# A 2D long convolution on one core: GpSimd makes the skip term t of pair j+2 in step j, where it made that of pair j+3

## The chip, the core and the metric

The kernel runs on one core of a Trainium2 chip. The metric is device time in microseconds (us) of one execution, as the median of several runs. Names used below: PE is TensorE (matrix products, into PSUM), DVE is VectorE, ACT is ScalarE, POOL is GpSimd, SP is SyncE, which here only issues DMAs (its queue is SPq in the trace). Each engine runs its own list of instructions in order and waits on semaphores.

## The reference

For an input `x` of shape (2, 128, 256, 256) the reference computes `x + conv(gn(x))`. `gn` is a group norm over groups of 4 channels. `conv` is a bidirectional long convolution along both image axes, with one pair of 256-tap kernels per channel and axis that are made from the parameters of a diagonal state-space model, plus a skip term with a factor `D` per channel:

```python
k_f = jnp.einsum('chm,chn->chmn', kf1, kf2)
y_f = jnp.einsum('bhmn,chmn->bchmn', u_f, k_f)
y = jnp.fft.irfftn(y_f, s=(P1, P2), axes=(-2, -1))[..., :L1, :L2]
y = y + jnp.einsum('bhxy,ch->bchxy', u, D)
...
x = x + _L0_conv_ref(_gn(x), ...)
```

## The kernel before, in words

**Units, pairs, groups, parts.** A unit is 4 channels of one image (1 MB in fp32), so there are 64. A pair is 2 channels of a unit; there are 128, numbered 0 to 127, and a loop index `j` counts them on every engine. Four pairs (both images of one channel group) share one weight tile `W`; 32 such groups. Sixteen channels are a part; there are 8, and the convolution kernels of the next part are made while a part is worked on ("tables").

**What a pair goes through.** The convolution is done as two matrix products with Toeplitz matrices, each with operands split in a high and a low fp16 half.
- SP loads a unit into one of 8 slots of `x_sb` (L331).
- DVE sums it (`sums`, 12 pairs ahead, L950); PE, ACT and POOL make the norm's coefficients of a group of 4 pairs from that (`newton` on POOL, L451 to L467).
- ACT makes the normalized `u_sb` and its high half `xh` (`split`, L650 and L657, 3 pairs ahead). POOL makes the low half `xl` (`low`, L475, one instruction, 3 pairs ahead).
- PE makes the first product of pair `j+1` (L783, 24 matmuls into `z_ps`); it waits for `xl` of the pair and, at each fourth pair, for the group's `W` (L771).
- ACT and DVE take `z_ps` out as `zh` and `zl`; PE makes the second product of pair `j` (L802) into `y_ps`.
- POOL makes `t = x * t_coef0 + t_coef1` (`residual`, L485, two instructions per pair), the skip terms of the pair, into one of 4 slots of `t_sb`. DVE adds the product onto `t` (`results`, L985), and SP stores the unit (L389).

**What sets the order.** The order is written out by hand: each engine's loop over `j` calls these functions with fixed leads. POOL's loop is `newton` (every fourth step), `low(j + 3)`, `residual(j + 3)`, `tables(j)`. SP has one queue for everything. Its loop over units `U` is

```python
if U + 8 < UNITS:
    sp.wait_ge(u_done, 2 * U + 2)
    sp.wait_ge(t_done, 2 * U + 2)
    load_x(U + 8)
if U:
    sp.wait_ge(y_done, 4 * U)
    sp.dma_start(out_v[...], t_sb[:, (U - 1) % 4, :, :]).then_inc(...)
...
if U % 2 == 0 and U and U // 2 + 1 < G:
    sp.wait_ge(s2_done, 4 * U)
    ...
    load_w(U // 2 + 1)
```

so the load of unit `U+8` waits until POOL has made `t` of pair `2U+1`, the last reader of that slot of `x_sb`. The store of unit `U-1` stands behind that load, and at even `U` the load of group `U/2+1`'s `W` (L338, 1032 KB out of `v_rows` in device memory) stands behind both. At `U = 6, 14, 22, ...` four small stores of the next part's rows (`v_rows`, L342) stand between, and the `W` load waits until they have landed (L400).

Of the kernel before, what the change touches and what calls it, by code (L numbers as in the profile page):

```python
# [50 lines left out]
LN2_HI = 0.693359375  # L51
LN2_LO = math.log(2.0) - LN2_HI
SPLIT_LEAD = 3
VAR_LEAD = 4
MEAN_LEAD = 8
STAT_LEAD = 12
# [4 lines left out]
def conv_block(nc, x, D, params, coefs, out):  # L61
# [6 lines left out]
    with ctx:  # L68
# [342 lines left out]
        def _(pool):  # L411
# [30 lines left out]
            def newton(gg):  # L442
                q, k = gg % 2, gg % 4
                m, r = negm[:, q, :], u_coef[:, k, 0, :]
                d = d_bc[:, GC * gg:GC * gg + GC].unsqueeze(1).to_broadcast([P, 2, GC])

                def wide(col):
                    return col.unsqueeze(2).to_broadcast([P, 2, GC])

                pool.wait_ge(ve_done, gg + 1)  # L450
                pool.tensor_tensor(r0[:, q, :], ve[:, q, :], minus_half[:, :], ALU.pow).then_inc(rec_done, 1)  # L451
                pool.wait_ge(rec_done, gg + 1)
                pool.tensor_tensor(nw[:, q, 0:2], r0[:, q, :], r0[:, q, :], ALU.mult).then_inc(nw_done, 1)
                pool.wait_ge(nw_done, gg * 4 + 1)
                pool.tensor_tensor(nw[:, q, 2:4], nw[:, q, 0:2], ve[:, q, :], ALU.mult).then_inc(nw_done, 1)
                pool.wait_ge(nw_done, gg * 4 + 2)
                pool.tensor_scalar(nw[:, q, 4:6], nw[:, q, 2:4], -0.5 * U_SCALE, 1.5 * U_SCALE, ALU.mult, ALU.add
                                   ).then_inc(nw_done, 1)
                pool.wait_ge(nw_done, gg * 4 + 3)
                pool.tensor_tensor(r, nw[:, q, 4:6], r0[:, q, :], ALU.mult).then_inc(nw_done, 1)  # L460
                pool.wait_ge(nw_done, gg * 4 + 4)
                pool.tensor_tensor(u_coef[:, k, 1, :], r, m, ALU.mult).then_inc(coef_done, 1)  # L462
                pool.tensor_tensor(t_coef[:, k, 0, :, :], d, wide(r), ALU.mult).then_inc(coef_done, 1)
                pool.wait_ge(coef_done, gg * 4 + 2)
                pool.tensor_tensor(t_coef[:, k, 1, :, :], t_coef[:, k, 0, :, :], wide(m), ALU.mult).then_inc(coef_done, 1)
                pool.wait_ge(coef_done, gg * 4 + 3)
                pool.tensor_scalar(t_coef[:, k, 0, :, :], t_coef[:, k, 0, :, :], 1.0, None, ALU.add).then_inc(coef_done, 1)  # L467

            def low(n):
                if n >= PAIRS:  # L470
                    return
                pool.wait_ge(xh_done, n + 1)
                if n >= 4:
                    pool.wait_ge(s1_done, n - 3)
                pool.tensor_tensor(xl[:, n % 4], u_sb[:, n % 4], xh[:, n % 4], ALU.subtract).then_inc(xl_done, 1)  # L475

            def residual(n):
                if n >= PAIRS:
                    return
                U, kk, b = n // 2, n // 4 % 4, n // 2 % 2  # L480
                pool.wait_ge(coef_done, 4 * (n // 4) + 4)
                if U >= 4:
                    pool.wait_ge(stored[U % 4], 16 * (U // 4))
                for c in (2 * (n % 2), 2 * (n % 2) + 1):
                    ins = pool.tensor_scalar(t_sb[:, U % 4, c, :], x_sb[:, U % 8, c, :],  # L485
                                             t_coef[:, kk, 0, b, c:c + 1], t_coef[:, kk, 1, b, c:c + 1],
                                             ALU.mult, ALU.add)
                ins.then_inc(t_done, 1)
# [27 lines left out]
            def tables(j):  # L516
                for c, at, r in timetable(j):
                    for i in counted(at["prod"], r):
                        products(c, i)
                    for k in counted(at["a"], r):  # L520
                        part_a(c, k)
                    for k in counted(at["sum"], r):
                        part_sum(c, 1 - k)
                    for i in counted(at["ang"], r):
                        angles(c, i)
                    for i in counted(at["expo"], r):
                        exponents(c, i)
# [11 lines left out]
            residual(0)  # L539
            low(2)  # L540
            residual(1)
            residual(2)
            for j in range(PAIRS):
                if j and j % 4 == 0 and j // 4 + 1 < G:
                    newton(j // 4 + 1)
                low(j + SPLIT_LEAD)
                if j == 0:
                    newton(1)
                residual(j + SPLIT_LEAD)
                tables(j)  # L550

        @block.scalar
        def _(act):
# [89 lines left out]
            def split(n):  # L643
                if n >= PAIRS:
                    return
                kk, b = n // 4 % 4, n // 2 % 2
                act.wait_ge(coef_done, 4 * (n // 4) + 1)
                if n >= 4:
                    act.wait_ge(xl_done, n - 3)
                act.activation(u_sb[:, n % 4],  # L650
                               x_pair(n).rearrange("p c (s q t) -> p (c s) t q", s=2, t=2),
                               ACT.Identity, bias=u_coef[:, kk, 1, b:b + 1], scale=u_coef[:, kk, 0, b:b + 1]
                               ).then_inc(u_done, 1)
                act.wait_ge(u_done, n + 1)
                if n >= 4:
                    act.wait_ge(s1_done, n - 3)
                act.activation(xh[:, n % 4], u_sb[:, n % 4], ACT.Copy).then_inc(xh_done, 1)  # L657

            def z_hi(n):
                if n >= PAIRS:  # L660
                    return
                act.wait_ge(s1_done, n + 1)
                if n >= 2:
                    act.wait_ge(s2_done, 2 * n - 2)
                act.activation(zh[:, n % 2], z_ps[:, n % 2].rearrange("p i (a r t) -> p (i a) t r", a=2, t=2)  # L665
                               [:, :, ::-1, ::-1], ACT.Copy, scale=Z_SCALE).then_inc(zh_done, 1)
# [51 lines left out]
            for j in range(PAIRS):  # L718
                if j and j % 4 == 0 and j // 4 + 1 < G:
                    variance(j // 4 + 1)  # L720
                if j == 1:

                    z_hi(j + 1)
                    split(j + SPLIT_LEAD)
                else:
                    split(j + SPLIT_LEAD)
                    if j == 0:
# [529 lines left out]
```

## Time and profile before

| What | Value |
|---|---|
| Time, median of 3 runs | 737.14 us (737.12 to 737.18) |
| The profiled execution's own time | 737.1 us |
| Its span in the trace | 735.3 us |
| PE busy | 716.1 us (97% of the span) |
| POOL busy | 634.0 us (86%) |
| DVE busy | 594.9 us (81%) |
| ACT busy | 529.6 us (72%) |
| Packets of the one DMA queue | 169.82 MB, 71.3% of 16 DMA engines' span |
| TensorE's granted clock, mean | 0.995 of full speed |

The profiled execution agrees with the median to 0.04 us; 1.8 us of it lie outside the span. The busy shares are averages over the whole run. The first 40 us make the tables of the first part, then the loop begins; a start of an instruction in the trace is counted from the start of the span.

### The profile page before, as it was taken

Reading aid. Unit: us, or ns where it says so; the run is one execution under the profiler, and the core shown is the slowest. Engines: PE = TensorE matmul, PEld = TensorE weight load, DVE = VectorE, ACT = ScalarE, POOL = GpSimd, SP = SyncE. Lnnn points to the kernel's source line nnn. Section 1 sums busy time; section 2 is a strip of 40 time slices with the busy share of each in tenths; the row PEclk is TensorE's granted clock in tenths of the full one; section 3 lists DMA queues with packets and bytes.
Section 4 is the critical chain, followed back from the end, with each engine's and each line's share of the span. In section 5 each row is a group of like instructions: output and inputs, shape, how many; then the busy total and the mean of one; then the engine's idle time right before and its main releaser. Section 6 shows DMA issues by size and latency. Waiting matters only on the chain.

```text
span 735.3 us, 17626 instructions
## 1 busy us (share of the span) xinstructions
PE 716.1 (97%) x6826; PEld 630.4 (86%) x6826; DVE 594.9 (81%) x1037; ACT 529.6 (72%) x669; POOL 634.0 (86%) x779
## 2 busy tenths in 40 slices
PE   4899999999999999999999999999999999999998
PEld 3788888888888888888888888888888888888887
DVE  7987979699977798778987899777997877775545
ACT  6998778766776778766896767777777667676651
POOL 2399999999989998999989999899989987877770
PEclk9899999999999999999999999999999999999999
DMA  8566688976778776877878867788758788655343
GB/s 310 192 158 227 200 267 266 304 232 226 246 247 272 241 240 219 282 241 233 270 247 254 249 217 247 256 250 274 227 196 290 244 260 254 230 154 171 123 135 147
DMA packets 135762, 170.93 MB, mean 232 GB/s; under 512 B 3200, under 2 KB 69760, under 8 KB 135680
## 3 DMA queue, kind: packets, MB, share of 16 engines
q1 hardware_dynamic: 135680, 169.82, 71.3%
q8 instruction: 54, 0.88, 0.5%
q14 instruction: 28, 0.23, 0.1%
HBM read 101.39 MB, written 67.63 MB: 230 GB/s over the span
## 4 chain that ended last, share of the span: by engine, by line
PE 87%; POOL 8%; ACT 2%; issue 2%; DVE 1%; DMA 0%; POOLq 0%
PE y_ps L802 42%; PE z_ps L783 42%; POOL t_sb L485 3%; POOL xl L475 3%; PE gen_ps L853 1%; POOL ang L432 1%; ACT u_sb L564 1%; PE st_ps L763 0%; POOL osc L432 0%; PE p_turn L830 0%; POOL g_a L432 0%; PE z_ps L802 0%; DMA a_in<-in_params 0%; POOL r L451 0%; PE p_kturn L830 0%
## 5 line engine op out<-in xcount | busy, mean ns | idle before, releaser
L783 PE MATMUL z_ps<-W,xh 128*128 128x256 f16 x2048 | 344.3, 273 | 3.0 <-POOL xl L475 2.9
L802 PE MATMUL y_ps<-W,zh 128*128 128x256 f16 x2032 | 342.9, 273 | 0.7 <-DVE t_sb L985 0.7
L475 POOL TENSOR_TENSOR xl<-u_sb,xh 128x1024 f16<-128x1024 f32 x128 | 273.2, 2134 | 33.8 <-ACT xh L657 30.8
L783 PE MATMUL z_ps<-W,xl 128*128 128x256 f16 x1024 | 278.5, 272 | 0.0
L802 PE MATMUL y_ps<-W,zl 128*128 128x256 f16 x1016 | 275.3, 271 | 0.0
L963 DVE SCALAR_TENSOR_TENSOR zl<-z_ps,zh 128x512 f16<-128x512 f32 x256 | 164.5, 684 | 128.0 <-ACT zh L665 127.9
L665 ACT ACTIVATE zh<-z_ps 128x1024 f16<-128x1024 f32 x128 | 130.7, 1021 | 130.5 <-PE z_ps L783 128.5
L783 PEld LDWEIGHTS z_ps<-W,xh 128*128 128x128 f16 x2048 | 198.5, 98 | 29.1 <-POOL xl L475 3.7
L802 PEld LDWEIGHTS y_ps<-W,zh 128*128 128x128 f16 x2032 | 194.8, 96 | 28.7 <-issue 1.2
L485 POOL TENSOR_SCALAR t_sb<-x_sb,t_coef 128x512 f32<-128x512 f32 x256 | 204.0, 806 | 0.0
L985 DVE SCALAR_TENSOR_TENSOR t_sb<-y_ps,y_bc,t_sb 128x512 f32<-128x512 f32 x254 | 177.8, 741 | 0.7 <-PE y_ps L802 0.7
L650 ACT ACTIVATE u_sb<-x_sb,u_coef 128x1024 f32<-128x1024 f32 x128 | 171.0, 1336 | 7.2 <-POOL u_coef L462 7.2
L950 DVE BATCH_NORM_STATS2 bst<-x_sb 128x6 f32<-128x512 f32 x240 | 152.7, 678 | 0.0
L657 ACT ACTIVATE xh<-u_sb 128x1024 f16<-128x1024 f32 x128 | 135.3, 1057 | 4.1
L802 PEld LDWEIGHTS y_ps<-W,zl 128*128 128x128 f16 x1016 | 100.8, 99 | 12.6
L783 PEld LDWEIGHTS z_ps<-W,xl 128*128 128x128 f16 x1024 | 100.6, 98 | 12.4
L451 POOL TENSOR_TENSOR r<-ve,minus_half 128x2 f32<-128x2 f32 x32 | 23.2, 724 | 23.1 <-ACT ve L626 23.1
L626 ACT ACTIVATE ve<-st_ps,eps_gn 128x2 f32<-128x2 f32 x32 | 8.4, 262 | 47.0 <-PE st_ps L763 45.2
L432 POOL TENSOR_TENSOR ang<-turned,steps 128x512 f32<-128x512 f32 (+1 forms) x42 | 37.5, 903 | 0.0
L997 DVE SCALAR_TENSOR_TENSOR osc<-osc,ang 128x512 f32<-128x512 f32 (+1 forms) x21 | 24.6, 1180 | 0.0
L432 POOL TENSOR_TENSOR osc<-osc,ang 128x512 f32<-128x512 f32 (+1 forms) x21 | 22.9, 1092 | 0.0
L992 DVE TENSOR_SCALAR osc<-ang,phase 128x512 f32<-128x512 f32 (+1 forms) x21 | 20.3, 995 | 0.0
(160 smaller groups left out, 369.6 us busy)
## 6 DMA issues: line engine op xcount, KB each, us to landing
x_sb<-in_x SPq DMA_DIRECT2D x64, 1024.0 KB, 6.3
out<-t_sb SPq DMA_DIRECT2D x63, 1024.0 KB, 5.4
W<-v_rows SPq DMA_DIRECT2D x31, 1032.0 KB, 8.2
W<-v_rows SPq DMA_DIRECT2D x8, 129.0 KB, 3.7
g_b<-osc SPq DMA_DIRECT2D x12, 64.0 KB, 4.1
v_rows<-v SPq DMA_DIRECT2D x32, 16.0 KB
out<-t_sb SPq DMA_DIRECT2D x1, 512.0 KB, 2.7
out<-t_sb SPq DMA_DIRECT2D x2, 256.0 KB, 2.3
```

Source lines behind the costliest of these rows:

```text
L432: return pool.tensor_tensor(out, a, b, op)
L475: pool.tensor_tensor(xl[:, n % 4], u_sb[:, n % 4], xh[:, n % 4], ALU.subtract).then_inc(xl_done, 1)
L485: ins = pool.tensor_scalar(t_sb[:, U % 4, c, :], x_sb[:, U % 8, c, :], t_coef[:, kk, 0, b, c:c + 1], t_coef[:, kk, 1, b, c:c + 1], ALU.mul ...
L650: act.activation(u_sb[:, n % 4], x_pair(n).rearrange("p c (s q t) -> p (c s) t q", s=2, t=2), ACT.Identity, bias=u_coef[:, kk, 1, b:b + 1] ...
L657: act.activation(xh[:, n % 4], u_sb[:, n % 4], ACT.Copy).then_inc(xh_done, 1)
L665: act.activation(zh[:, n % 2], z_ps[:, n % 2].rearrange("p i (a r t) -> p (i a) t r", a=2, t=2) [:, :, ::-1, ::-1], ACT.Copy, scale=Z_SCAL ...
L783: ins = pe.matmul(z_ps[:, n % 2, i, L * t:L * t + L], u[:, n % 4, 2 * i + s, t, :], W[:, g % 2, row + half, s:s + L], start=n_mm == 0, sto ...
L802: ins = pe.matmul(second_out(n, i, s), z[:, n % 2, 2 * i + t, s, :], W[:, w, row + half, t:t + L], start=n_mm == 0, stop=n_mm == 5)
L950: dve.bn_stats(bst[:, q, u, c + i, :], x_sb[:, U % 8, c + i, :]).then_inc(bn_done, 1)
L963: ins = dve.scalar_tensor_tensor(zl[:, k, :, s, :], z_v[:, :, 1 - s, ::-1], Z_SCALE, zh[:, k, :, s, :], ALU.mult, ALU.subtract)
L985: dve.scalar_tensor_tensor(t_v, y_v, y_bc[:, ch + i:ch + i + 1], t_v, ALU.mult, ALU.add).then_inc(y_done, 1)
L997: dve.scalar_tensor_tensor(flat(osc, c, i), flat(osc, c, i), MAGIC, flat(ang, c, i) if c else first_angles(i), ALU.subtract, ALU.subtract) ...
```

## The change

In step `j`, POOL makes `t` of pair `j+2` where it made that of pair `j+3`, and ahead of the loop it makes `t` of pairs 0 and 1 where it made those of 0, 1 and 2. Nothing else is edited; the changed file has one line more, so that its line numbers are one higher from L54 on.

```diff
 SPLIT_LEAD = 3
+T_LEAD = 2
...
             residual(0)
             low(2)
             residual(1)
-            residual(2)
             for j in range(PAIRS):
...
                 low(j + SPLIT_LEAD)
                 if j == 0:
                     newton(1)
-                residual(j + SPLIT_LEAD)
+                residual(j + T_LEAD)
                 tables(j)
```

POOL's list where the loop begins, before: the `xl` rows are those of pairs 1, 2 and 3, the first `t_sb` row is pair 0, the `x4` row is pairs 1 and 2, and the last row begins `newton(1)`.

```order
L475 TENSOR_TENSOR xl<-u_sb,xh 128x1024
L485 TENSOR_SCALAR t_sb<-x_sb,t_coef 128x512 x2
L475 TENSOR_TENSOR xl<-u_sb,xh 128x1024
L485 TENSOR_SCALAR t_sb<-x_sb,t_coef 128x512 x4
L475 TENSOR_TENSOR xl<-u_sb,xh 128x1024
L451 TENSOR_TENSOR r<-ve,minus_half 128x2
```

The same place in the changed kernel:

```order
L476 TENSOR_TENSOR xl<-u_sb,xh 128x1024
L486 TENSOR_SCALAR t_sb<-x_sb,t_coef 128x512 x2
L476 TENSOR_TENSOR xl<-u_sb,xh 128x1024
L486 TENSOR_SCALAR t_sb<-x_sb,t_coef 128x512 x2
L476 TENSOR_TENSOR xl<-u_sb,xh 128x1024
L452 TENSOR_TENSOR r<-ve,minus_half 128x2
```

Two `t` instructions have gone from in front of `xl` of pair 3. From there on POOL's list has the same kinds of instructions in the same order, but each place that held `t` of pair n now holds that of pair n-1; the two instructions come back at the very end, behind the last `xl`.

SP's list at `U = 1` and `U = 2`, before, with the semaphores that each DMA waits for:

```order
L331 DMA x_sb<-in_x 128x4x512 [waits t_done,u_done]
L389 DMA out<-t_sb 128x4x512 [waits results_done]
L331 DMA x_sb<-in_x 128x4x512 [waits t_done,u_done]
L389 DMA out<-t_sb 128x4x512 [waits results_done]
L338 DMA W<-v_rows 128x16x258 [waits second_product_done]
```

The same place in the changed kernel:

```order
L332 DMA x_sb<-in_x 128x4x512 [waits t_done,u_done]
L390 DMA out<-t_sb 128x4x512 [waits results_done]
L332 DMA x_sb<-in_x 128x4x512 [waits t_done,u_done]
L390 DMA out<-t_sb 128x4x512 [waits results_done]
L339 DMA W<-v_rows 128x16x258 [waits second_product_done]
```

Nothing moved on SP; what each `t_done` wait stands for now comes one step later in POOL's list.

## Rows read from the trace of the kernel before

**Rows 1.** Waits of PE, whole run: us in total, times, longest us.
```profile
PE z_ps L783 <- POOL xl L475: 2.9, 4, 1.4
```
**Rows 2.** Timeline of PE: first matmuls of first products 5, 8, 9, 11, 12, 16, 48.
```profile
63.65 0.39 PE L783 MATMUL z_ps<-W,xh 128*128 128x256 f16 x2 [1.39 <-POOL xl L475]
...
80.80 0.38 PE L783 MATMUL z_ps<-W,xh 128*128 128x256 f16 x2
...
86.79 0.39 PE L783 MATMUL z_ps<-W,xh 128*128 128x256 f16 x2 [0.43 <-POOL xl L475]
...
98.00 0.39 PE L783 MATMUL z_ps<-W,xh 128*128 128x256 f16 x2 [0.46 <-POOL xl L475]
...
104.67 0.38 PE L783 MATMUL z_ps<-W,xh 128*128 128x256 f16 x2
...
126.09 0.38 PE L783 MATMUL z_ps<-W,xh 128*128 128x256 f16 x2
...
298.89 0.38 PE L783 MATMUL z_ps<-W,xh 128*128 128x256 f16 x2
```
**Rows 3.** Timeline of POOL: t of pairs 2, 5, 6, 10, 14, 46, and xl of 3.
```profile
45.77 1.51 POOL L485 TENSOR_SCALAR t_sb<-x_sb,t_coef 128x512 f32<-128x512 f32 x2
...
47.26 2.13 POOL L475 TENSOR_TENSOR xl<-u_sb,xh 128x1024 f16<-128x1024 f32 x1
...
63.59 1.51 POOL L485 TENSOR_SCALAR t_sb<-x_sb,t_coef 128x512 f32<-128x512 f32 x2
...
68.19 1.55 POOL L485 TENSOR_SCALAR t_sb<-x_sb,t_coef 128x512 f32<-128x512 f32 x2
...
91.00 2.00 POOL L485 TENSOR_SCALAR t_sb<-x_sb,t_coef 128x512 f32<-128x512 f32 x2
...
111.71 1.53 POOL L485 TENSOR_SCALAR t_sb<-x_sb,t_coef 128x512 f32<-128x512 f32 x2
...
281.18 1.66 POOL L485 TENSOR_SCALAR t_sb<-x_sb,t_coef 128x512 f32<-128x512 f32 x2
```
**Rows 4.** Timeline of ACT: the normalized input of pair 4.
```profile
51.49 1.41 ACT L650 ACTIVATE u_sb<-x_sb,u_coef 128x1024 f32<-128x1024 f32 x1 [1.19 <-POOL u_coef L462]
```
**Rows 5.** Timeline of SP: DMAs issued at U = 2, 4 and 6.
```profile
65.17 0.37 SPq L331 DMA_DIRECT2D x_sb<-in_x  x1
...
66.36 0.50 SPq L338 DMA_DIRECT2D W<-v_rows  x1
...
88.31 0.37 SPq L331 DMA_DIRECT2D x_sb<-in_x  x1
88.73 0.53 SPq L389 DMA_DIRECT2D out<-t_sb  x1
89.30 0.51 SPq L338 DMA_DIRECT2D W<-v_rows  x1
...
115.53 1.30 SPq L342 DMA_DIRECT2D v_rows<-v  x4
118.33 0.38 SPq L338 DMA_DIRECT2D W<-v_rows  x1
```
**Rows 6.** DMA issues at 66.36, 89.30, 88.73, 118.33, 133.09: KB, us to landing.
```profile
W<-v_rows SPq DMA_DIRECT2D x1, 1032.0 KB, 13.0
...
W<-v_rows SPq DMA_DIRECT2D x1, 1032.0 KB, 12.1
...
out<-t_sb SPq DMA_DIRECT2D x1, 1024.0 KB, 9.3
...
W<-v_rows SPq DMA_DIRECT2D x1, 1032.0 KB, 5.8
...
g_b<-osc SPq DMA_DIRECT2D x1, 64.0 KB, 4.0
```
**Rows 7.** Windows: us, busy of PE, PEld, DVE, ACT, POOL, granted clock, DMA share, GB/s.
```profile
27.00:28.00 1.00, 0.31 (x21) 0.34 (x25) 0.55 (x2) 1.00 (x1) 0.75 (x4) 0.50 0.06 25
62.00:64.00 2.00, 0.61 (x8) 0.49 (x7) 0.71 (x2) 2.00 (x5) 2.00 (x2) 1.00 0.14 51
```

## The prediction

> **What bounds the kernel now.** I read the chain of work that ended last first. From pair 11 on it is nothing but PE's two products, so from there the end can only move if PE is made to wait. Ahead of that, through the first dozen steps of the loop, the chain runs through POOL instead: `xl`, `t`, the norm's coefficients and the tables follow each other with hardly a gap, and PE waits for them. The list of waits prices that: PE waited 2.9 us in four places for `xl` [rows 1]. The timeline of PE has them at the first products of pairs 5 (1.39 us), 9 (0.43) and 11 (0.46), the rest being pair 7's [rows 2]. So POOL bounds the first dozen pairs, and less work in front of `xl` there is worth something, at most those 2.9 us. Last I read SP's queue, because the change moves what SP waits for: its loads of `W` are not on the chain of before, but two of them turn out to land shortly ahead of their first use.
>
> **What POOL gains.** One pair of `t` leaves the place in front of `xl` of pair 3. That pair is the row at 45.77, and `xl` of pair 3 begins at 47.26 [rows 3], so POOL's list from there on moves 47.26 - 45.77 = 1.49 us forward. At most it is the pair's whole 1.51 us. At least it is 1.19: that is what ACT waited for POOL's coefficients ahead of `u_sb` of pair 4 [rows 4], and ACT can't begin earlier than that, if it should come to hold POOL up. I take 1.49, since `xl` itself was what POOL had queued. Everything in POOL's list behind keeps its order, and the two instructions that come back at the end stand behind the last `xl`, beside PE's last products. The first product of pair 5 loses its wait of 1.39, and PE is then held by POOL alone, 1.49 earlier than before: the first product of pair 8 could begin at 80.80 - 1.49 = 79.31 [rows 2].
>
> **What SP loses.** SP's load of unit `U+8` waits for `t` of pair `2U+1`, and that `t` now stands one place later in POOL's list. At `U = 2` SP waited for `t` of pair 5, which ended at 63.59 + 1.51 = 65.10, and issued the load of `x` at 65.17, 0.07 later [rows 3, 5]. In the changed kernel `t` of pair 5 sits where pair 6 sat, ending at 68.19 + 1.55 - 1.49 = 68.25, so `x` goes out at 68.32. Behind it in SP's list are the store of a unit (ready long before) and `W` of group 2, which the first product of pair 8 needs.
>
> When does that `W` land? Before, it was issued at 66.36 and landed 13.0 us later, at 79.36, which is 14.19 after the `x` at the head of the burst [rows 5, 6]. At `U = 4` the same three DMAs took 89.30 + 12.1 - 88.31 = 13.09. A burst of `x`, store and `W` thus needs 13.1 to 14.2 us, and the burst from 68.32 lands `W` between 81.4 and 82.5, say 82.0. PE wants it at 79.31: **a new wait of 2.1 to 3.2 us**, where before 1.44 us were to spare. Against before, the first product of pair 8 comes 82.0 - 80.80 = 1.2 us later (0.6 to 1.7).
>
> Some of it is given back. PE arrives later at pairs 9 and 11, where it waited 0.43 and 0.46 for `xl`; POOL is still 1.49 early, so these 0.89 go. At pair 11 PE stands 0.3 us later than before (-0.3 to +0.8).
>
> Group 3, at `U = 4`: SP waits for the place of pair 10, ending at 91.00 + 2.00 - 1.49 + 0.07 = 91.58 [rows 3]. `W` lands 13.1 to 14.2 later, 104.7 to 105.8, and the first product of pair 12 began at 104.67 [rows 2]. I take 105.2, +0.5 in all (0.3 to 1.1).
>
> Group 4, at `U = 6`, is of another kind: its `W` is read from rows of `v_rows` that are stored just before, and SP waits for those stores. Before, they were issued at 115.53, `W` at 118.33, 2.80 later, and it flew 5.8 us to 124.1, for a product at 126.09 [rows 2, 5, 6]. Now `x` goes out at 111.71 + 1.53 - 1.49 + 0.07 = 111.82 with a store right behind it. Such a store lands 88.73 + 9.3 - 88.31 = 9.7 us after its `x`, here at 121.5. Do four stores of 16 KB pass the two megabytes ahead of them? The row of `g_b` speaks against it: 64 KB issued right behind a store took 4.0 us [rows 6]. I let them land 0.3 after the store, a tenth of their 2.80, because they are queued long before it ends. `W` is issued at 121.8 and lands at 127.6: +1.5 us against 126.09. If they do overtake, `W` is issued 2.80 after 115.53 + 0.5 and lands at 124.6, and the total stays at +0.5; if their 2.80 lie wholly behind the store, `W` lands at 130.1 and the total is +4.0. The 4.0 of the small DMA is nearest to my value.
>
> The Trainium skill ("DMA: Bandwidth & Descriptors", section "Queues, rings and completion order") says that each DMA engine takes descriptors in the order of its ring, and that a completion count lands only after every earlier write of that engine. [...]
>
> Later groups: six more `W` loads follow such row stores. For group 12 the `x` in front would go out at 281.18 + 1.66 + 0.07 = 282.91 [rows 3]: POOL waits for ACT there, so nothing of the 1.49 is left. By the same steps, `W` lands at 282.91 + 9.7 + 0.3 + 5.8 = 298.7, and pair 48 began at 298.89 [rows 2]. That is just in time, so I put 0.1 us on all six together; if each is 0.5 us late it is 3. The other groups have no row stores, and a burst from 282.91 would bring theirs by 297.1, with 1.8 to spare.
>
> **Sum**, against the profiled execution's 737.1 (the median is 737.14, so no correction): -1.5 from POOL and +3.0 from the two late `W`s, which is the +1.5 at pair 16, and 0.1 later: 737.1 + 1.5 + 0.1 = **738.7 us**.
>
> **Rivals.**
> *The wait also lowers TensorE's clock.* In the window from 27 to 28 us, after PE had stood nearly idle, the granted clock was 0.50, the 1.2 GHz level; around the wait of 1.39 us at 62 it stayed at 1.00 [rows 7]. The new wait lies beyond both. If the clock falls for as long as from pair 8's product to pair 9's, 86.79 - 80.80 = 6.0 us, half of that work, 3.0 us, is lost. Then pair 8's 1.2 becomes 4.2, less 0.89 is 3.3; group 4's `W` at 127.6 is no longer late, and the time is 737.1 + 3.3 = 740.4. For it: the idle time is the longest of the loop. Against it: PE works densely before and after.
> The Trainium skill ("TensorE: Matmul & The Clock Gate", "Part 1: The HAM clock gate") calls the half rate the default that activity lifts, and a wait for a DMA in the loop a way back to it. The window at 27 us agrees; no row of the loop shows it.
>
> *The transfers are hidden* (the other side: faster). If `W` of group 2, issued at some 69.3, landed by 79.31, in 10.0 us, PE would keep all of POOL's gain: 737.1 - 1.5 = 735.6. For it: a `W` on its own took 5.8 [rows 6]. Against it: behind `x` and a store, 13.0 and 12.1.
>
> *Only group 2 and 3 are late*: the row stores overtake, or the burst is faster than 9.7. Then +0.3 to +0.5: 737.5.
>
> **How the numbers follow.** The forecast has 0.55, the clock 0.20, hidden transfers 0.08, a partial stall 0.17. A measurement of this kernel tells no change from one of 0.2%, 1.47 us, so the bounds are 735.67 and 738.61. The forecast's own 738.7 sits on the upper one: I count 0.32 of its 0.55 as slower and 0.23 as same. The clock is slower, the partial stall same, and of the hidden case 0.06 is faster. Together slower 0.52, same 0.42, faster 0.06. The range of 8 in 10 leaves out the hidden case below and the largest sums of late groups above: 736.9 to 740.6.
>
> **What would show it.** Right: in the timeline of SP the third `x` load of the loop is near 68.3 and not 65.2; PE's waits name a DMA of `W` ahead of pair 8, 2 to 3 us long, and the waits for `xl` at pairs 5, 9 and 11 are gone; a second wait for `W` of about 1 us stands ahead of pair 16; from there on PE has no wait over 0.5. Wrong: no wait on `W` at all, with POOL's `xl` of pair 11 1.5 us earlier (the hidden case), waits ahead of pairs 32, 48, 64 and on (the later groups were mis-sized), or a granted clock under 1 behind 80 us.

## The result, and the profile after

The changed kernel takes 740.3 us (median of 5 runs, 738.33 to 741.82), the kernel before beside it 737.18 (5 runs, 737.12 to 737.33): a ratio of 1.0038 [1.0026, 1.005], so 0.4% slower. Beside the loss stands a second thing to explain: the runs of the change lie 3.5 us apart, those of before, taken beside them, 0.2. The profiled execution took 739.01, with a span of 737.2.

First the list of PE's waits, after (us in total, times, longest us).

```profile
PE z_ps L783 <- DMA W<-v_rows: 4.0, 2, 2.8
...
PE z_ps L783 <- POOL xl L476: 0.7, 1, 0.7
```

The waits for `xl`, 2.9 us in four places before [rows 1], have shrunk to pair 7's. A wait for `W` has come up in their place; of its two places one is 2.8 us long, the other the 1.2 of the loop's very first product. Before has none there, yet the 1.2 is not the change's doing: a kernel that starts as before (`e5_late_only`, below) has 1.3 in that place. And it costs nothing: pair 5, next, comes early. The timeline of PE, after, has the first matmuls of the first products of pairs 5, 8, 12 and 16.

```profile
62.17 0.39 PE L783 MATMUL z_ps<-W,xh 128*128 128x256 f16 x2
...
82.26 0.37 PE L783 MATMUL z_ps<-W,xh 128*128 128x256 f16 x1 [2.79 <-DMA W<-v_rows]
...
106.35 0.38 PE L783 MATMUL z_ps<-W,xh 128*128 128x256 f16 x2
...
127.76 0.38 PE L783 MATMUL z_ps<-W,xh 128*128 128x256 f16 x2
```

Against [rows 2], pair 5 is 1.48 us early, pair 8 is 1.46 late, pair 12 1.68 late and pair 16 1.67 late. From there to the end of the run only 0.25 is added. So the whole loss of this execution is made between pairs 5 and 16, and nearly all of it at pair 8.

The reason for the wait stands in the timelines of POOL (`xl` of pair 3, and `t` of pair 5) and of SP, and in the landing of `W` (KB, us from issue to landing), after.

```profile
45.74 2.13 POOL L476 TENSOR_TENSOR xl<-u_sb,xh 128x1024 f16<-128x1024 f32 x1
...
66.70 1.57 POOL L486 TENSOR_SCALAR t_sb<-x_sb,t_coef 128x512 f32<-128x512 f32 x2
```
```profile
68.34 0.37 SPq L332 DMA_DIRECT2D x_sb<-in_x  x1
68.76 0.50 SPq L390 DMA_DIRECT2D out<-t_sb  x1
69.31 0.50 SPq L339 DMA_DIRECT2D W<-v_rows  x1
```
```profile
W<-v_rows SPq DMA_DIRECT2D x1, 1032.0 KB, 12.9
```

`xl` of pair 3 begins 1.52 us earlier than in [rows 3]. But `t` of pair 5 ends at 68.27, and 0.07 later SP issues the load of `x`, 3.17 after its place in [rows 5]. `W`, third in that burst, lands at 82.2.

The chain of work that ended last, after, from SP's burst to pair 9, reads the same way.

```profile
68.07 0.67 DVE t_sb L985
68.74 0.02 issue
68.76 0.50 SPq L390
69.26 0.05 issue
69.31 12.91 DMA W<-v_rows
82.22 0.05 issue
82.26 4.47 PE z_ps L783 x24
86.73 2.65 PE y_ps L802 x24
```

Two things are to be seen. The chain leaves SP through DVE, because DVE's instruction ended last before the store's issue; but SP issued `x` at 68.34 for 0.37 us and went straight on, so it was the wait in front of `x` that held it (the first experiment shows the same store going out at 64.78). And the product of pair 8 takes 4.47 us from its first matmul's start to its last one's end. Before, the same 24 matmuls began at 80.80 [rows 2], and the last of them is this row, so that they took 83.33 + 0.27 - 80.80 = 2.80 us:

```profile
83.33 0.27 PE L783 MATMUL z_ps<-W,xl 128*128 128x256 f16 x1
```

(The chain counts each later product from the end of the one ahead, which it overlaps a little, and so has 2.65 there.) The windows of after show why the product took so long (columns as in [rows 7], the granted clock behind the engines' busy times).

```profile
82.00:83.00 1.00, 0.74 (x4) 0.56 (x5) 0.97 (x4) 0.00 (x0) 1.00 (x2) 0.66 0.95 170
83.00:84.00 1.00, 1.00 (x7) 0.69 (x6) 0.33 (x2) 0.00 (x0) 1.00 (x2) 0.50 0.67 231
84.00:85.00 1.00, 1.00 (x7) 0.69 (x6) 0.00 (x0) 0.00 (x0) 1.00 (x1) 0.50 1.05 229
85.00:86.00 1.00, 1.00 (x7) 0.79 (x6) 0.00 (x0) 0.00 (x0) 1.00 (x3) 0.63 0.95 274
86.00:87.00 1.00, 1.00 (x11) 0.88 (x10) 0.00 (x0) 0.23 (x1) 1.00 (x3) 1.00 1.01 385
```

PE is full in all four windows from 83 on, but makes 7 matmuls in each of the three with a granted clock of 0.50 to 0.63 (0.50 is the 1.2 GHz level), and 11 at 1.00 (2.4 GHz). The half clock costs 4.47 - 2.80 = 1.67 us, and it began right behind the wait of 2.79.

Group 4, ahead of which the forecast put another wait, has none in this execution. SP's timeline of that burst, after, and the landing of its `W`:

```profile
111.63 0.37 SPq L332 DMA_DIRECT2D x_sb<-in_x  x1
112.87 0.64 SPq L390 DMA_DIRECT2D out<-t_sb  x1
115.80 2.15 SPq L343 DMA_DIRECT2D v_rows<-v  x4
120.50 0.38 SPq L339 DMA_DIRECT2D W<-v_rows  x1
```
```profile
W<-v_rows SPq DMA_DIRECT2D x1, 1032.0 KB, 5.6
```

`W` lands at 126.1. At the place of before, 126.09, that would have been just in time, and PE, slowed at pair 8, came at 127.76 anyway.

### The profile page after: what moved, and what is told of

It is laid out like the page before. It is cut to its first block, busy times and chain, and to the rows that moved or that the text cites. A ratio compares the mean times of both kernels' runs of the same rounds, so it can differ in the third digit from the quotient of the medians.

```text
span 737.2 us, 17626 instructions
## 1 busy us (share of the span) xinstructions
PE 716.8 (97%) x6826; PEld 630.9 (86%) x6826; DVE 589.8 (80%) x1037; ACT 529.5 (72%) x669; POOL 634.4 (86%) x779
## 4 chain that ended last, share of the span: by engine, by line
PE 83%; DVE 8%; DMA 4%; ACT 2%; issue 2%; SPq 0%; DVEq 0%; ACTq 0%
PE z_ps L783 41%; PE y_ps L802 40%; DMA W<-v_rows 3%; DVE t_sb L985 1%; DVE bst L950 1%; DVE zl L963 1%; PE gen_ps L853 1%; ACT zh L665 1%; ACT u_sb L650 1%; DMA v_rows<-v 1%; DVE osc L992 1%; DVE osc L997 1%; PE st_ps L763 0%; PE z_ps L802 0%; SPq L343 0%
## 5 line engine op out<-in xcount | busy, mean ns | idle before, releaser
L997 DVE SCALAR_TENSOR_TENSOR osc<-osc,ang 128x512 f32<-128x512 f32 (+1 forms) x21 | 22.1, 1058 | 0.0
```

Source lines behind the costliest of these rows:

```text
L997: dve.scalar_tensor_tensor(flat(osc, c, i), flat(osc, c, i), MAGIC, flat(ang, c, i) if c else first_angles(i), ALU.subtract, ALU.subtract) ...
```

## The experiments

The theory: POOL does gain its 1.5 us, and the order of SP's queue loses more than that, by holding `W` behind a wait for `t` that comes later. A first rival is that POOL's new order itself costs something, or that other orders of SP alone explain the time. A second question is the clock: does it make the spread, and how much of the loss?

**The x load last in SP's step** (`e1_x_last`), with the change and without it (`e2_x_last_lead3`). The edit is the same in both; the second has GpSimd's order of before.

```diff
             for U in range(UNITS):
-                if U + 8 < UNITS:
-                    sp.wait_ge(u_done, 2 * U + 2)
-                    sp.wait_ge(t_done, 2 * U + 2)
-                    load_x(U + 8)
                 if U:
...
                     load_w(U // 2 + 1)
+                if U + 8 < UNITS:
+                    sp.wait_ge(u_done, 2 * U + 2)
+                    sp.wait_ge(t_done, 2 * U + 2)
+                    load_x(U + 8)
```

> The change kept, but SP issues the load of x as the last DMA of its step, behind the store and the load of W, where it was the first. Theory (SP's order): W of group 2 no longer stands behind the wait for t, is issued near 65 us and lands well ahead of 79.3; no wait of PE for W anywhere, POOL's 1.49 us are kept: 735.6 us, with the runs within 0.3 us of each other. Rival (POOL's gain is not real, because PE would then wait for ACT or DVE): 737.1 us. Rival (the DMAs are late because the three of a step run in one burst, in whatever order): PE still waits for W, 738 to 741 us.

> The kernel before, with only SP's order edited: the load of x is the last DMA of its step. Theory: nothing on the chain hangs on it, since POOL's list is that of before and sets the first dozen pairs: 737.1 us, with PE's four waits for xl of 2.9 us in all. If the new order is a gain by itself: under 736.5 us. If the later load of x starves DVE's sums: over 738 us.

With the change: 735.66 us (11 runs, 735.57 to 736.06), ratio 0.9981 [0.9972, 0.9989] to the kernel before. Without it: 737.08 (11 runs, 737.06 to 737.36), ratio 1.0 [0.9992, 1.0009]. All that PE's first products wait for POOL or a `W`, SP's timeline at `U = 2` and the landing of `W`, in the kernel with the change:

```profile
PE z_ps L783 <- POOL xl L476: 1.6, 3, 0.7
```
```profile
64.78 0.38 SPq L386 DMA_DIRECT2D out<-t_sb  x1
65.20 0.51 SPq L339 DMA_DIRECT2D W<-v_rows  x1
68.49 1.43 SPq L332 DMA_DIRECT2D x_sb<-in_x  x1
```
```profile
W<-v_rows SPq DMA_DIRECT2D x1, 1032.0 KB, 8.2
```

The load of `x` still goes out at 68.5, but `W` no longer stands behind it and lands at 73.4, 6 us ahead of pair 8. The spread is gone too. The two kernels together price the parts: POOL's new order is worth 737.08 - 735.66 = 1.42 us, SP's order alone nothing, and the change with SP's old order loses 740.3 - 735.66 = 4.6 us on SP's queue, with what the half clock behind its waits adds. This kernel beats the one before, by 0.2%.

**The lead of two only at the start** (`e3_start_only`) **and only behind it** (`e5_late_only`). In the first POOL makes up the pair of `t` at step 16 and goes on as before; the second is as before up to there and skips a pair of `t` at step 16.

```diff
-                residual(j + T_LEAD)
+                residual(j + (T_LEAD if j <= PART else SPLIT_LEAD))
+                if j == PART:
+                    residual(j + SPLIT_LEAD)
```
```diff
-                residual(j + T_LEAD)
+                if j != PART:
+                    residual(j + (SPLIT_LEAD if j < PART else 2))
```

> The change up to step 16 of the loop, where POOL makes two pairs of t and has its old lead of 3 from then on. Theory (start stall, lowered clock, and a varying part from the later groups with row stores): the wait for W ahead of pair 8 of 2.1 to 3.2 us and the half clock behind it stay, no wait after pair 16: 738.8 us, with the runs within 0.5 us of each other. Rival (nearly all of the loss comes from the later groups): 735.6 to 737.3 us. Rival (the spread of the runs comes from the start): still 738.3 to 741.8 us.

> The kernel before up to step 15 of the loop (three pairs of t ahead, lead 3); at step 16 POOL makes no t, and from there on the lead is 2. Theory (the later groups cost little, since their W lands 0.1 to 2 us ahead of its use): POOL's four early waits of 2.9 us are those of before, no half clock, 737.1 to 737.8 us, with a wait of PE for W of under 0.7 us in all behind pair 16. Rival (the later groups carry a good part of the loss): 738.5 us or more.

Start only: 741.41 (6 runs, 738.33 to 742.59), ratio 1.0046 [1.0029, 1.0063]. Late only: 737.77 (11 runs, 737.4 to 738.19), ratio 1.0005 [0.9996, 1.0014], with no wait for `W` behind the loop's first product; 737.77 - 737.21 = 0.56 us is what the later groups cost, too little to be told from no change. So the loss and the spread are both made at the start. My expectations for the start alone were wrong on both: 738.8 us, with the runs within 0.5 us of each other. The profile of the first, PE's timeline at pairs 8 and 16 and two windows, shows a second way in which it can go:

```profile
82.38 0.39 PE L785 MATMUL z_ps<-W,xh 128*128 128x256 f16 x2 [2.94 <-DMA W<-v_rows]
...
128.85 0.54 PE L785 MATMUL z_ps<-W,xh 128*128 128x256 f16 x2 [2.46 <-DMA W<-v_rows]
```
```profile
82.00:85.00 3.00, 2.62 (x24) 2.35 (x25) 1.25 (x4) 0.00 (x0) 3.00 (x3) 1.00 0.84 227
...
129.00:130.00 1.00, 1.00 (x6) 0.73 (x5) 0.00 (x0) 0.00 (x0) 1.00 (x2) 0.50 1.05 406
```

Here the clock stays at 1.00 behind the wait of 2.94 at pair 8. PE therefore comes early to pair 16, waits 2.46 us for that `W`, and there the clock falls. A spread alone is no sign of a falling clock, though: of the 21 runs of the kernel before that were taken beside the late-only kernel, three took 738.34 to 739.47, at a mean granted clock of 1.000.

**The changed kernel again**, profiled twice more (`e6_change_again_a`, `e6_change_again_b`), with nothing edited.

> The changed kernel once more, for a second profile beside the first (739.01 us). Theory: the time is set at the first products of pairs 8, 12 and 16, by how long PE waits for W there and whether the clock falls behind a wait. Where the clock falls at pair 8 alone: 739.0 us, with no wait at pair 16. Where it does not fall at pair 8: waits of about 1 us at pairs 12 and 16, 738.3 to 738.8 us, or 741 to 742 us with the clock falling at pair 16. Rival (later groups cause the spread): waits for W behind pair 20, of 1 to 3 us in all.

> The changed kernel a third time, for one more profile; as the run before: 738.3 to 741.8 us, with all that is lost lost at pairs 8 to 16 by the theory, and 1 to 3 us of it behind pair 20 by the rival.

They took 741.24 and 742.17. The first waits 3.02 us at pair 8, its clock falls there (the product takes 4.46), and it waits 1.01 more at pair 16, because `W` of group 4 was issued at 123.92 and landed at 129.5, where the first profile has 120.50 and 126.1:

```profile
129.58 0.39 PE L783 MATMUL z_ps<-W,xh 128*128 128x256 f16 x2 [1.01 <-DMA W<-v_rows]
```
```profile
123.92 0.38 SPq L339 DMA_DIRECT2D W<-v_rows  x1
```

That is not one of the courses that I had expected: a fall at pair 8 was to leave no wait at pair 16. Of the second these are PE's timeline at pairs 8 and 16, and the windows behind each:

```profile
82.33 0.39 PE L783 MATMUL z_ps<-W,xh 128*128 128x256 f16 x2 [2.79 <-DMA W<-v_rows]
...
129.46 0.40 PE L783 MATMUL z_ps<-W,xh 128*128 128x256 f16 x1 [3.12 <-DMA W<-v_rows]
```
```profile
83.00:84.00 1.00, 1.00 (x12) 0.89 (x10) 0.40 (x2) 0.00 (x0) 1.00 (x2) 1.00 1.04 303
...
130.00:131.00 1.00, 1.00 (x7) 0.68 (x6) 0.00 (x0) 0.00 (x0) 1.00 (x2) 0.50 1.06 410
```

The same wait of 2.79 us that lowered the clock in the first profile of the change left it at 1.00 here, and the fall came at pair 16. In all four profiles with the lead of two at the start, SP's old order and nothing in the waits, the clock fell exactly once behind the loop's first pairs, at pair 8 in two and at pair 16 in two.

**Extra matmuls that keep PE busy in the wait** (`e4_clock_kept`, `e9_clock_kept_three`). Ahead of pair 8's first product PE makes 24 more matmuls into the bank that this product then overwrites, from the other half of `W`; in the second kernel also 8 ahead of pair 12 and 16 ahead of pair 16. The output is not touched.

```diff
+                if n == 8:
+                    pe.wait_ge(xl_done, n + 1)
+                    pe.wait_ge(zl_done, n - 1)
+                    for _ in range(24):
+                        pe.matmul(z_ps[:, 0, 0, 0:L], xh[:, n % 4, 0, 0, :], W[:, 1, 0, 0:L], start=True, stop=True)
                 if n >= 2 and n % 4 == 0:
```

> The change, with 24 extra matmuls on PE ahead of the first product of pair 8, into the bank that this product then overwrites, so that PE works while W is still on its way. Theory (the half clock behind the wait costs 1.7 us): pair 8's first product takes 2.8 us again and not 4.5, the granted clock stays 1.00 from 80 to 90 us, and the time falls by up to 1.7 us, to 738.0 to 738.9 us as a median, with the spread of the later groups left. Rival (the clock does not matter, PE then only waits for the next W): 740.3 us.

> The change, with extra matmuls on PE ahead of the first products of pairs 8, 12 and 16 (24, 8 and 16), each into the bank that the product then overwrites, so that PE works while W is on its way. Theory (the spread is the clock falling behind these three waits): the median is 738.7 to 739.5 us and the runs lie within 1 us of each other. Rival (the spread has another cause, such as how long the bursts take or the later groups): 738.7 to 741.8 us as before.

With pair 8 alone: 739.4 (5 runs, 738.78 to 741.59), ratio 1.0034 [1.0022, 1.0046]. That is above the 738.0 to 738.9 that I expected, and the runs still lie 2.8 us apart. Its profiled execution (738.83) has the clock at 1.00 from 32 us on; PE's timeline at pairs 8, 12 and 16, SP's issue of `W` of group 4, and a window:

```profile
81.93 0.38 PE L788 MATMUL z_ps<-W,xh 128*128 128x256 f16 x2
...
105.49 0.28 PE L788 MATMUL z_ps<-W,xh 128*128 128x256 f16 x1 [0.98 <-DMA W<-v_rows]
...
127.81 0.28 PE L788 MATMUL z_ps<-W,xh 128*128 128x256 f16 x1 [0.73 <-DMA W<-v_rows]
```
```profile
121.64 0.38 SPq L339 DMA_DIRECT2D W<-v_rows  x1
```
```profile
82.00:85.00 3.00, 3.00 (x29) 2.66 (x28) 1.29 (x4) 0.23 (x1) 3.00 (x3) 1.00 0.93 222
```

That is the course that the forecast worked out, pair by pair. With all three places: 740.09 (5 runs, 740.01 to 740.18), ratio 1.0037 [1.0024, 1.005], and in its profile the clock doesn't fall in the loop. The spread has gone from 3.5 us to 0.17. The median came out above what I expected, because the 16 extra matmuls at pair 16 overshoot: `W` had landed at 127.3 and the product began at 129.05, 1.7 us that the experiment itself costs. The overshoot also hides a `W` of group 4 that lands up to 1.7 us later, so this experiment takes two sources of spread away at once, the clock and that landing, and doesn't tell how much each makes. That not all of the spread is the clock's is seen from the two profiles of the change in which it fell at the same place, pair 8: they differ by 129.58 - 127.76 = 1.82 us at pair 16, 0.65 of it (82.91 against 82.26) since pair 8's own `W`.

**`W` ahead in the burst, the wait for t kept** (`e7_w_ahead_in_burst`). At `U` of 2, 4 and 6 SP still waits for `t` first, then issues the row stores and `W`, and only then `x` and the store. All other steps are the change's.

```diff
                     sp.wait_ge(t_done, 2 * U + 2)
-                    load_x(U + 8)
...
+                ahead = U in (2, 4, 6)
+                for part in ("w", "xy") if ahead else ("xy", "w"):
+                    if part == "xy":
+                        if U + 8 < UNITS:
+                            load_x(U + 8)
...
+                        continue
...
+                        load_w(U // 2 + 1)
```

> The change, with SP's order edited at three steps only, those that load W of groups 2, 3 and 4: there SP still waits for the late t first, but then issues W (with its row stores) ahead of the load of x and the store, and not behind them. All later steps are as in the change. Theory: of the 13 us to landing some 8 are the queue ahead of W; W of group 2 is issued near 68.3, lands near 74 and PE does not wait for it, nor for groups 3 and 4, so that POOL's 1.49 us stay: 735.7 us plus what the later groups cost, which the theory takes as 0 to 0.3 us. Rival (the wait for t alone makes W late): PE still waits at pair 8, 738 us or more. Rival (later groups cause the spread): 736.5 to 739 us with a spread of 2 us.

735.86 (11 runs, 735.64 to 736.77), ratio 0.9981 [0.9972, 0.9991]. SP's timeline at `U = 2`:

```profile
68.35 0.37 SPq L339 DMA_DIRECT2D W<-v_rows  x1
68.77 1.19 SPq L332 DMA_DIRECT2D x_sb<-in_x  x1
```

`W` flies 7.1 us and lands at 75.45, early enough. So the late wait alone does no harm, and neither did the place behind `x` and a store alone, before: it takes both, 3.2 us of waiting and some 6 us (12.9 against 7.1) behind two megabytes. The later steps, where SP's old order stands, cost some 735.86 - 735.66 = 0.2 us in this kernel, which is no more than what the medians of before beside the two differ by (737.25 and 737.10).

**A lead of one, with x last** (`e8_lead1_x_last`): one more pair of `t` leaves the place ahead of the loop.

```diff
-T_LEAD = 2
+T_LEAD = 1
...
             low(2)
-            residual(1)
             for j in range(PAIRS):
```

> The version with the load of x last in SP's step, and the lead of t cut once more, to 1: one pair of t ahead of the loop. Theory: the xl of pair 3 can move forward by 0.2 us only, since its xh ends at 45.5 us, and t of pair 7 would end 2 us behind the time at which DVE now adds onto it, so little is won and DVE waits: 735.3 to 737 us. Rival (another 1.5 us in front of xl is worth as much again): 734.2 us.

735.97 (11 runs, 735.69 to 737.36), ratio 0.9982 [0.9974, 0.9991]: no better than the lead of two at 735.66. With `x` last PE's waits for `xl` are 1.6 us in three places, and this step leaves them at 1.7 (its profile is of its slowest run). POOL's list has nothing more to give in this way.

## Why the prediction came out as it did

The time fell into the range and on the side that had the larger chance, but 1.6 us above the predicted 738.7: it is 3.1 us above before, where 1.6 was forecast. That it lies in the range is in part luck: the range took in the clock rival's 740.4, a sum that was met by other terms than the rival's. By its steps:

*POOL gains 1.49: right.* Pair 5 begins 1.48 earlier, and the pair of kernels with `x` last measures 1.42 at the end.

*SP's load of `x` at `U = 2` goes out at 68.32 and `W` lands at 82.0: right.* 68.34 and 82.2, with a new wait of 2.79 where 2.1 to 3.2 was said. The chain of waits from `t` to `x` to `W` is shown twice over, by taking `x` out of the way and by putting `W` ahead of it. The rival of hidden transfers falls with it: it happens only when SP's order is changed.

*0.89 us is given back at pairs 9 and 11: too small.* From pair 8's end to pair 12 the change makes up 1.46 + 1.67 - 1.68 = 1.45 us. The two waits are counted from the end of the matmul ahead, which an unstalled product overlaps by some 0.15 us, so each cost that much more than its row says. And a third wait was left out of the sum, that of a product for the tables (`gen_ps`) for POOL, ahead of pair 12; before has this row, and after has no such wait:

```profile
PE gen_ps L853 <- POOL g_a L432: 0.2, 1, 0.2
```

*Groups 3 and 4, 105.2 and 127.6: right where the clock holds.* With extra matmuls at pair 8 the products began at 105.49 and 127.81, `W` of group 4 was issued at 121.64 (forecast 121.8), and the run took 738.83.

*That the row of `g_b` speaks against overtaking: misread.* The store ahead of it before, issued at 132.62, took 5.2 us:

```profile
132.62 0.38 SPq L389 DMA_DIRECT2D out<-t_sb  x1
```
```profile
out<-t_sb SPq DMA_DIRECT2D x1, 1024.0 KB, 5.2
```

It landed at 137.82, and `g_b` at 133.09 + 4.0 = 137.09, ahead of it. So the 0.3 us that the forecast put between the big store's landing and the issue of `W` was not supported by its row. It came out near all the same: in five of the six profiles with the lead of two at the start and SP's old order `W` of group 4 was issued 0.03 to 0.80 us behind that landing. In the sixth it was issued ahead of it (last section).

*That the clock holds was the step that failed.* The forecast had 0.55 for it and the clock rival 0.20; all four profiles of the lead at the start with SP's old order and nothing in the waits have one fall, and a granted clock under 1 behind 80 us was one of the forecast's own signs of being wrong. What I put against the rival, that PE works densely before and after, did not keep the clock up. The Trainium skill ("TensorE: Matmul & The Clock Gate", "Part 1: The HAM clock gate") names a wait for a DMA in the loop as a way back to the half rate: the trace agrees, with 0.50 behind waits of 2.46 to 3.12 us, but not behind each of them.

*The rival's price was mis-sized, and its sum came near by other terms.* A fall costs 1.67 us, not 3.0 (1.34 at pair 16 in the last profile, 4.71 - 3.37 below): the half rate did not last the 6.0 us from one pair's product to the next; in the first profile it ended within pair 8's. And "group 4's `W` is then no longer late" held in one profile of the two that fell at pair 8. Counted at pair 16 against before, the profiles of the change itself stand at +1.67 (fall at 8, no wait at 16), +3.49 (fall at 8, wait of 1.01 at 16) and 129.46 - 126.09 = +3.37 with the fall still to come, which makes +4.71 a pair later. These, and not one course, make up the spread, and the median of 740.3 is one between them; the course of the fastest run, 738.33, was not profiled.

*`W` of group 4 flies 5.8 us: not always.* In the two profiles where the clock fell at pair 16 it flew 7.2 and 7.5, from 121.65 and 121.89. What slowed it there was not tried.

*Later groups 0.1: small, as said.* 0.25 to 0.64 in the three profiles of the change, 0.56 when they alone have the lead of two.

What stays open is why one wait of 2.79 us lowers the clock and another does not, and how much of the spread is the clock's and how much the landing of `W` of group 4.

## What to carry to other kernels

When work is put later on one engine, list every DMA queue that waits for it, and everything that stands behind that wait in the queue's order: here two megabytes and a weight load with 1.4 us to spare. In such a queue, put the transfer whose condition comes last behind those that are ready, above all behind the one that the bounding engine waits for; that turned a loss of 3 us into a gain of 1.4. And where a change leaves TensorE idle for 2 to 3 us in dense work, count a stretch at half clock as a likely second cost, of 1.3 to 1.7 us here, and take several runs and more than one profile, since the fall came at different pairs and the runs spread.

## What the runs showed of the hardware beyond that

The half clock comes and goes with waits of much the same length: 2.79 us gave 0.50 in one execution and 1.00 in another of the same kernel, 2.94 gave 1.00, 2.46 gave 0.50. In both profiles with matmuls that fill the wait at pair 8 it stayed away.

Small stores can report ahead of a larger one issued before them. SP's timeline of the last profile of the change, and the landing of its stores of 1024 KB:

```profile
112.35 0.57 SPq L390 DMA_DIRECT2D out<-t_sb  x1
114.22 1.72 SPq L343 DMA_DIRECT2D v_rows<-v  x4
121.89 0.38 SPq L339 DMA_DIRECT2D W<-v_rows  x1
```
```profile
out<-t_sb SPq DMA_DIRECT2D x1, 1024.0 KB, 11.2
```

The large store landed at 112.35 + 11.2 = 123.55, and `W`, which waits for the four small ones, was issued at 121.89. The forecast had the small ones report behind the whole large store; in this run they did so at least 1.66 us ahead of its end. The Trainium skill ("DMA: Bandwidth & Descriptors", "Queues, rings and completion order") orders completions within each DMA engine only, and says that they are not in the order of issue for one issuing engine. This run agrees, by those 1.66 us, and `g_b` before by 0.73. In this run the forecast's 121.8 for the issue of `W` was met by a course that it had set aside.
